# A graph network kernel: the products beside the edge groups are dealt evenly, half ahead of the node steps

**Trace summary.** The page is one execution under the profiler, slowest core; times in us unless marked ns, Lnnn a source line. Parts: engine busy times, 40 slices in busy tenths (PEclk is TensorE's granted clock), DMA queues, the critical chain, the costliest instruction groups (busy, mean ns, idle before and its releaser), DMA issues.

```text
span 572.2 us, 14423 instructions
## 1 busy us (share of the span) xinstructions
PE 492.5 (86%) x4288; PEld 396.0 (69%) x4288; DVE 441.5 (77%) x1717; ACT 328.2 (57%) x817; POOL 395.6 (69%) x423
## 2 busy tenths in 40 slices
PE   1189999999999798988979998988989998989994
PEld 0056777777778566866766776866867877867894
DVE  4599777868877979787887788788878797887462
ACT  1177657656665666566655666556656556555353
POOL 6777777777777777777777777777777777775000
PEclk9999999975558787789987798869978889889797
DMA  7623333233323233333332333233332333331022
GB/s 237 172 74 83 85 81 91 74 93 87 87 77 91 75 84 92 86 80 88 84 90 74 94 84 82 77 86 83 86 87 75 87 85 82 84 82 46 1 58 58
DMA packets 74336, 48.98 MB, mean 86 GB/s; under 512 B 53474, under 2 KB 67229, under 8 KB 74125
## 3 DMA queue, kind: packets, MB, share of 16 engines
q0 software_dynamic: 13312, 27.23, 17.0%
q1 hardware_dynamic: 60941, 20.77, 14.8%
HBM read 36.12 MB, written 1.60 MB: 66 GB/s over the span
## 4 chain that ended last, share of the span: by engine, by line
POOL 40%; PE 32%; issue 16%; DVE 5%; ACT 3%; DMA 2%; SPq 1%; DVEq 0%; ACTq 0%
POOL work L808 34%; PE ps L843 12%; PE ps L900 7%; POOL AT L808 6%; PE ps L915 5%; PE ps L887 2%; ACT AT L1054 2%; PE ps L604 2%; PE ps L622 1%; PE ps L667 1%; DMA bases<-in_first 1%; DVE work L987 1%; DVE work L977 1%; DVE work L1021 1%; PE ps L918 1%
## 5 line engine op out<-in xcount | busy, mean ns | idle before, releaser
L808 POOL DMA_INDIRECT work<-in_x,idx x336 | 318.5, 948 | 103.6 <-issue 100.9
L1054 ACT CAST AT<-ps 128x350 f32 x416 | 197.0, 473 | 83.3 <-PE ps L918 44.5
L915 PE MATMUL ps<-work 128*128 128x350 f16 x416 | 141.1, 379 | 30.2 <-ACT AT L1054 14.7
L987 DVE TENSOR_SCALAR work<-ps,work 128x350 f16<-128x350 f16 x416 | 136.1, 387 | 1.6 <-issue 1.6
L900 PE MATMUL ps<-work 128*128 128x39 f32 x672 | 111.3, 323 | 5.1 <-issue 4.6
L900 PEld LDWEIGHTS ps<-work 128*128 128x128 f32 x672 | 103.6, 235 | 16.2 <-issue 11.9
L843 PE MATMUL ps<-AT 128*128 128x128 bf16 (+1 forms) x1575 | 113.0, 233 | 0.4 <-DVE AT L695 0.4
L915 PEld LDWEIGHTS ps<-work 128*128 128x128 f16 x416 | 55.3, 133 | 75.5 <-ACT AT L1054 36.4
L843 PEld LDWEIGHTS ps<-AT 128*128 128x128 f16 (+1 forms) x1575 | 104.3, 106 | 0.8 <-DVE AT L695 0.6
L808 POOL DMA_INDIRECT AT<-in_x,idx x80 | 76.0, 950 | 24.4 <-issue 23.5
L977 DVE TENSOR_SCALAR work<-ps,work 128x128 f16<-128x128 f16 x416 | 88.2, 273 | 4.9 <-issue 4.9
(11 more groups left out here) (122 smaller groups left out, 471.4 us busy)
## 6 DMA issues: line engine op xcount, KB each, us to landing
work<-work SPq DMA_DIRECT2D x312, 32.0 KB
work<-in_x,idx POOLq DMA_INDIRECT x336, 2.4
work<-in_efT SPq DMA_DIRECT2D x52, 64.0 KB
hT<-in_xT SPq DMA_DIRECT2D x1, 1600.0 KB, 11.4
xb<-in_x SPq DMA_DIRECT2D x25, 64.0 KB
out<-work SPq DMA_DIRECT2D x6, 256.0 KB
AT<-in_x,idx POOLq DMA_INDIRECT x80
AT<-in_rows SPq DMA_DIRECT2D x1, 512.0 KB, 4.1
```

The lines of the kernel that those rows point to most:

```text
L808: pool.indirect_dma_start(gathered_tile(u, j)[0:n, :], None, x, bass.IndirectOffsetOnAxis(idx[0:n, t:t + 1], 0))\
L915: nc.tensor.matmul(psA[j % 2], own[j], mv[:, u % 2, j, :], start=True, stop=False, skip_group_check=True).then_inc(mv_used, 1)
L987: nc.vector.tensor_scalar(mv[:, k, j, :], iota_ps[:, 0:CCOLS], m_key[:, t:t + 1], None, ALU.is_equal).then_inc(mv_done, 1)
L1054: nc.scalar.copy(AT[:, :, bass.ds(base[j], CWIN)], psA[j % 2].rearrange("p (a w) -> p a w", w=CWIN)).then_inc(copied, 1)
```

**Old kernel.**

- measured, median of 3: 572.9 us
- profiled execution: 573.99 us, span 572.2 us
- mean granted PE clock: 0.864 of full
- PE busy: 492.5 us (86%)
- GpSimd (POOL) busy: 395.6 us (69%)
- VectorE (DVE) busy: 441.5 us (77%)
- ScalarE (ACT) busy: 328.2 us (57%)
- the product matmuls, L843 with AT: x1575, 113.0 us, 233 ns mean

**Computes.**

```python
e = (edge_feat @ We1 + be1) @ We2 + be2
msg = relu(e + node_feat[src])
pooled = segment_sum(msg, dst)
h = (1 + eps) * node_feat + pooled
h = bn(relu(bn(h @ Wm1 + bm1)) @ Wm2 + bm2)
x1 = layernorm(node_feat + h)                    # layer 0

out1 = x1 @ W1.T + b1
aggr = segment_sum(x1[src], dst)
out = layernorm(x1 + out1 + aggr @ W2.T + b2)    # layer 1
```

**Change tried.** The room of a slot is no longer 36 matmuls from the first ready batch on, but 0 before slot 20, 15 from 20, 18 from 45, 24 from 60 and 30 from 80. The products of a slot are now in two parts: the first half, or less where a batch opens in it, goes ahead of the node steps (node_pe_counts, which has the transpose and the second product of the node network), the rest stays at the slot's end. The code for a second group of counts in a slot goes; it was never used, as EXTRAS is 0. Repeats of matmuls (repeats()) come in as an option, and are off: BUSY and FIRST_FEATURES are 0, so all their counts are 0 and each matmul runs once as before.

```diff
+ROOMS = [(20, 15), (45, 18), (60, 24), (80, 30)]
+
+def room_of(u):
+    return max((v for v in ROOMS if v[0] <= u), default=(0, 0))[1]
...
     for u in range(GROUPS):
-        room = FILL
+        room = room_of(u)
...
+BUSY, FIRST_FEATURES = 0, 0
...
+            def begun(u):
+
+                opens = [n for n, (s, pair) in enumerate(FILLERS[u]) if s is not None and pair == s.pairs[0]]
+                return min([len(FILLERS[u]) // 2] + opens)
+
-            def fill(u):
-                for s, (d, b) in FILLERS[u]:
+            def fill(products_of):
+                for s, (d, b) in products_of:
...
                 for v in COUNTED[u][:1]:
-                    counts(v, (2, 3))
+                    counts(v, (2, 3), 1 + COUNTS_AGAIN[u])
+                fill(FILLERS[u][:begun(u)])
                 node_pe_counts(pe, u)
-                for v in COUNTED[u][1:]:
-                    counts(v, (0, 1))
-                    counts(v, (2, 3))
                 if u + 1 < GROUPS:
-                    features(u + 1)
-                fill(u)
+                    features(u + 1, 1 + FEATURES_AGAIN[u])
+                fill(FILLERS[u][begun(u):])
                 node_pe_end(pe, u)
```

More of the change, by code:

```diff
@@ L143, with repeats @@
 SUMS, FILLERS, LEFT = plan()
+BUSY, FIRST_FEATURES = 0, 0
+def repeats():
+    counts, features = [0] * GROUPS, [0] * GROUPS
+    for u in range(GROUPS - 4):
+        tiles = GROUP * len(COUNTED[u])
+        lacking = BUSY - tiles * (CCOLS + BLOCKS) - GEDGES - 2 * GROUP * 2 * WIN - PARTS * BLOCK * len(FILLERS[u])
+        if lacking > GEDGES:
+            counts[u] = 1
+            lacking -= tiles * CCOLS
+        features[u] = max(0, -(-lacking // GEDGES))
+    return counts, features
+COUNTS_AGAIN, FEATURES_AGAIN = repeats()
 EVICT = {}
@@ L879, in edges_pe, with features @@
         def edges_pe(pe):
-            def features(u):
+            def features(u, times):
                 k, e0 = u // 2 % 2, u % 2 * GEDGES
@@ L885, in features @@
                     pe.wait_ge(sum_done, u)
-                for j in range(GROUP):
+                for j in list(range(GROUP)) * times:
                     mm = nc.tensor.matmul(psE[:, j * D:(j + 1) * D], ef[0:STACK, k, e0 + j * P:e0 + (j + 1) * P],
@@ L902, in sums, with counts @@
                 mm.then_inc(p_done, 1)
-            def counts(u, of):
+            def counts(u, of, times):
                 own = [ob[:, u % 2, j, :] for j in range(GROUP - 1)] + [ob_last[:, u % BUFS, :]]
@@ L914, in counts @@
                     pe.wait_ge(mv_done, t + 1)
-                    nc.tensor.matmul(psA[j % 2], own[j], mv[:, u % 2, j, :], start=True, stop=False,
-                                     skip_group_check=True).then_inc(mv_used, 1)
+                    for _ in range(times):
+                        mm = nc.tensor.matmul(psA[j % 2], own[j], mv[:, u % 2, j, :], start=True, stop=False,
+                                              skip_group_check=True)
+                    mm.then_inc(mv_used, 1)
                     nc.tensor.matmul(psA[j % 2].rearrange("p (a w) -> p a w", w=CWIN)[:, :, 0], ahead[j],
@@ L935, in fill @@
                         mm.then_inc(sum_mm, 1)
-            features(0)
+            features(0, 1 + FIRST_FEATURES)
             for u in range(GROUPS):
                 for v in COUNTED[u][:1]:
-                    counts(v, (0, 1))
+                    counts(v, (0, 1), 1 + COUNTS_AGAIN[u])
                 if u:
@@ L1041, in edges_dve @@
                 node_dve_end(dve, u)
-                if u + 1 < GROUPS:
-                    for v in COUNTED[u + 1][1:]:
-                        one_hots(v)
             add(GROUPS - 1)
@@ L1073, in edges_act @@
                     copy_counts(v, (2, 3), base[0])
-                for v in COUNTED[u][1:]:
-                    copy_counts(v, (0, 1), base[1])
-                    copy_counts(v, (2, 3), base[1])
                 if u < HCUTS:
```

**Predicted.** GpSimd's 416 gathers were taken as the bound, then last node steps and 405 product matmuls. Gains of 0 to 1 and 0 to 1.4 us, less 0 to 1 us lost, were summed as 572.9 minus about 1.2: 571.7 us, range 568.8 to 574.6.

**After the run.** The edit saved 0.57% of the run time.

The changed kernel takes 570.89 us (median of 7 runs, 569.85 to 572.29) against 574.32 us for the kernel before in 7 runs (572.44 to 575.07). The ratio is 0.9943, 95% interval 0.9926 to 0.996, which is 3.3 us of 572.9 (572.9 x 0.0057). The profiled execution took 571.36 us, with a span of 569.5 us against 572.2 us, so the two profiles hold 2.7 us of it.

A forecast was written before the change was run, and what follows sets the result against it.

The forecast's parts named there:

- faster by over 0.5%: Outcome class for the whole kernel, given chance 0.25, beside within 0.5% at 0.62 and slower at 0.13.
- The two gains in the sum: 0 to 1 us from GpSimd's waits for PE, and 0 to 1.4 us from a shorter final run.
- its three terms: GpSimd waits gain 0 to 1 us, final run gains 0 to 1.4 us, delayed node steps lose 0 to 1 us.
- GpSimd's gathers bound the kernel up to the last of them: Before the last gather at 523.5 us: seven waits for PE, 2.1 us in all; even dealing returns at most about 2 us.
- The new deal places 0 to 8 products more: In the final product run: up to 24 matmuls fewer, 1.4 us, from an old deal of 479 products done.
- readiness of the blocks decides: In the slots: unready blocks limited the old deal, with 96 to 119 matmuls in most four-slot stretches, room for 144.
- Smaller bursts let PE reach the last group up to 1 us sooner: Near the end: bursts of 36 become 30, PE up to 1 us sooner, but last gathers hold the group's place.
- Half of the products ahead of the node steps costs up to 1 us: At the node steps: standing behind 15 matmuls, 0.9 us at 57 ns, loses 0 to 1 us.
- The other side: Late: delayed node steps make GpSimd wait, some 15 products more remain (45 matmuls, 2.6 us): 577 us; slower, chance 0.13.

**Why the time fell by 3.3 us where 1.2 us were forecast.**

The main cause of the gain is the deal of the last slots. The kernel before ran 36, 36, 36 and 0 product matmuls in slots 99 to 102, the changed one 30, 30, 30 and 18. With bursts put back into those four slots alone, the changed kernel lost the gain (ratio to before 0.9993, 0.9975 to 1.0011, where the full change has 0.9943). With only those four slots dealt evenly, the kernel before took 0.9971 of its time (0.9955 to 0.9987), half of the gain. Where the other half comes from is not shown. Even portions from slot 80 on, with bursts up to slot 79, gave no more in the timed runs (0.9977, 0.9957 to 0.9998). Those portions put GpSimd's gathers, not PE, on the chain from 420 to 500 us, but that alone is not the gain: the kernel with bursts in the last four slots had it too (77.0% of that window) and gained nothing clear.

The forecast was 571.7 us and the range 568.8 to 574.6 us, and the median of 570.89 us lies in it; but the forecast saving of 1.2 us is little more than a third of the measured 3.3 us, and "faster by over 0.5%", which is what the ratio gives (0.57%, interval 0.40 to 0.74%), had a chance of 0.25. The two gains in the sum, GpSimd's waits and more products, gave nothing; what gave the time stood outside the sum. So the direction and the place within the range owe something to luck. The sum did not give its own 1.2 us either: the middles of its three terms make 0.7 us. Point by point:

- **GpSimd's gathers bound the kernel up to the last of them, and even dealing could give back at most 2 us there.** Nothing of it came, and nothing could: the seven waits for PE were 0.3 us each, as long as the gap behind every gather, so they delayed no gather. They fell from 2.1 to 0.9 us, and the last gather was issued at 524.3 us against 523.5 us.
- **The new deal places 0 to 8 products more, for up to 1.4 us.** Its low end came: both deals place exactly 474 of 625 and leave 151, so the term was nothing (the prediction counted 479 and 146, since it left out 15 matmuls just ahead of the final run). The final run is 405 matmuls and 23.15 us in both. That readiness of the blocks decides, and not the room, was right.
- **Smaller bursts let PE reach the last group up to 1 us sooner, but the last gathers hold that group at about the same place.** This is the step that failed. The first node step behind the last gather came at 527.37 us and not 528.78 us, though that gather was issued 0.8 us later: from the gather to the step it is 3.10 us and was 5.31 us. Before, PE and VectorE were what was late there, not the gather: the addition of the last group's features to the gathered rows started 5.2 us behind the last gather's issue (528.64 against 523.47), where the median from issue to landing is 2.4 us. A burst of 36 stood ahead of the next slot's counts, and VectorE's work of slot 102 waited behind it. That work takes 4.36 us before and after, so the 18 matmuls that moved into slot 102 lie in PE's waits there and cost no time; ahead of it they are 1.0 us at 57 ns. The work starts 1.4 us sooner (522.87 against 524.28), and this is the whole advance of the step.
- **PE's clock in the last node steps was not in the sum at all.** Before, it was at 0.60 and 0.55 of full from 528 to 536 us, after a stretch in which PE was busy 2.70 us of 4; after the change PE is busy 3.66 us of 4 there, and the clock is 1.00. Step to final run took 12.32 us and takes 11.04 us, 1.3 us. Of the eight kernels profiled (before, the change and six variants), the three with an empty slot 102 have the low clock behind it (0.50 to 0.66 in 528 to 532 us). Of the five with a filled one, the three that put half of a slot's products ahead of the node steps have 1.00 up to the final run; the two that put all of them at the end fell, to 0.67 in 528 to 532 us and to 0.57 in 532 to 536 us. The Trainium skill's page "TensorE: Matmul & The Clock Gate", in "Part 1: The HAM clock gate", says that activity releases the throttle; the trace of the kernel before agrees in that the clock fell behind the stretch with more idle time (2.70 us busy of 4). The two that fell with a filled slot (3.65 and 3.66 us busy of 4) show that filling it does not keep the clock up by itself; whether the half in front did, or chance, one profile of each kernel cannot tell.
- **Half of the products ahead of the node steps costs up to 1 us.** Neither a gain nor that cost can be told apart with the even deal, and with bursts it costs a little: with the old deal and the half in front the kernel took 1.0022 of the time of before (1.0004 to 1.004), and the even deal without it has 0.9957 (0.9943 to 0.9971) against 0.9943 (0.9926 to 0.996) with it. The deal is the part that works.
- **The other side, later node steps and 15 products more for 577 us,** did not come: no product more was left. Its 45 matmuls, 2.6 us, lead from 572.9 to 575.5 us; the other 1.5 us to 577 had no price.

Worked out from the two profiles: the first node step comes 1.4 us sooner (528.78 - 527.37) and it is 1.3 us less from there to the final run (12.32 - 11.04): 2.7 us, the difference of the spans.

What stays open: how much of the timed gain is the clock, since it was seen in one execution of each kernel and no run held the clock alone; where the half of the gain that the last four slots alone don't give comes from; and whether the even deal of slots 20 to 79 adds anything (bursts up to slot 79 gave 0.9977, 0.9957 to 0.9998, against 0.9943 for the full change).

**What to carry to other kernels.**

Filler work behind a paced stage is best judged at the last few steps: a burst just ahead of the last arrivals stands in front of the work that must follow them, while in the step behind it, where PE waits for VectorE, the same matmuls cost nothing (4.36 us with 18 of them or with none). An empty step there leaves PE partly idle, and in all three profiles that had one the clock was low in the serial part that comes next. Count first how much work the new deal really places; here it was the same to the product, and only its place mattered. When a forecast says "the input sets this point", compare the issue of the last input with the first step that needs it: 5.2 us where 2.4 us is the landing told that something else was late. And a wait of 0.3 us that replaces a gap of 0.3 us is no time to be won.

**What was not expected of the hardware.**

PE's clock fell to the lower level for the last node steps before the change although PE had been busy 4.00 us of 4 in 520 to 524 us and was busy 3.83 us of 4 in the window of the fall; between the two it was busy 2.70 us of 4. The changed kernel had 3.66 us there and kept the clock, but with the even deal and all products at the slot's end it had 3.66 us too and the clock fell to 0.67. The stretch is serial, so the lower clock costs there in full: four float32 matmuls 1.22 us in place of 0.71 us. Earlier in the kernel, where the gathers set the pace, a low clock cost nothing that the chain shows: in 140 to 180 us of the kernel before it was 0.54, the chain there is GpSimd's gathers and their gaps alone, and 33 gathers ran in 40 us as in the windows at 0.74 and 0.83.
